# One vision layer on eight cores: four reorderings in TensorE's program, and one cast moved to ScalarE

## The chip, the cores and the metric

The kernel runs on one Trainium2 chip, on all 8 of its cores at once. Each core works on one image of the batch of 8 and has no traffic with the others. The time of a run is that of the slowest core, in device microseconds (us). A profiled execution records every instruction of every core; all rows below are of its slowest core, core 6, unless another is named.

The engines are named as in the profile: PE is TensorE's matmul, PEld its weight load, DVE is VectorE, ACT is ScalarE, POOL is GpSimd, SP issues the DMAs.

## What is computed

For each image of 3 x 64 x 64 pixels the reference makes 256 tokens of 192 features, runs one attention layer and one quantised feed-forward layer on them, in fp32:

```python
outs = [_level(x, idx, W, b, p, GP) for idx, W, b, p in Ws]      # patches of 1, 2, 4 pixels, 64 features each
outs = [outs[0]] + [_interp_linear(o, n_tokens) for o in outs[1:]]   # 64 and 16 tokens spread to 256
h = jnp.concatenate(outs, axis=-1) @ Wf.T + bf
# attention, 12 heads of 16 features, on the layer norm of h
attn = softmax(einsum('bhqd,bhkd->bhqk', q * SCALING, k) + 1.0)
h = h + einsum('bhqk,bhkd->bhqd', attn, v) @ w_out.T + b_out
# feed-forward, 768 hidden features, weights and activations rounded to int8 steps
y = gelu(_layernorm(h) @ quant(W1).T + b1)
h = h + fq(fq(y, s_gelu) @ quant(W2).T + b2, s_out)
```

`_level` gathers pixels by an index list (a Hilbert curve) and multiplies groups of 16 by W.

## The kernel before

Each engine has its own program, written out in order by hand; semaphores join them. PSUM has 8 banks; `plan(bank, stage)` fixes ahead of time which stage uses which bank in which order. On TensorE `claim(stage)` waits until the last user of the bank has freed it, `filled` marks the bank as full, other engines wait for that with `take`, mark it as read with `free`, and `read` waits for that mark. An engine executes its program strictly in order, so what stands behind a waiting instruction waits too.

The stages, with the lines that the profile names:

- Gather of pixels. Products with one-hot rows (L354) pick rows, VectorE narrows them by predicated copies (L832), ScalarE copies the result out (`G`, L642, a helper that makes every plain copy).
- Tokens. The patches of 2 and 4 pixels are turned (L383, L384). `R` is a 128 x 192 matrix in a bank: a first product with the pixel weights and biases (L386), then the products of the 2-pixel level (o1, four products, L390, into R by L407) and the 4-pixel level (o2, sixteen products, L395, into R by L409). ScalarE adds the biases between (`o1w` L694, `o2w` L700). The pixels of each half of the tokens are turned (`pixels_turned`, L402) and placed beside the interpolation weights (`place`, L642). The product with R (L415) gives `h`, for two halves t of 128 tokens.
- `keep_clock(n, bank)` (L342) makes n products of 512 columns whose result nobody reads. Below they are called dummies. There are twelve at the start, two among the gathers, one ahead of `h`, ten while the first norm is computed and six while the second is, with two more behind it.
- Norm, turn and projection. VectorE makes the norm; the features are turned (L422, L423) and projected (L437 to L445) with fp32r operands, split into high and low parts. In the profile fp32r products appear as one record, fp32 products as two.
- Attention, by pairs of heads. Step T of nine steps: `spread_heads` (L457) puts the queries and keys of a pair into one bank, ScalarE copies them (`Q1`, then two key copies into `KK`). `row_scores` (L489) make scores whose row maxima VectorE takes (`shift`, L980), `shift_queries` (L467) and VectorE's sum (`QS`, L994) fold them into the queries, `scores` (L499) make them transposed, ScalarE takes the exponentials (L766; L770 for the last head, in two halves), `weigh` (L517) multiplies with the values. `weigh` works on four heads at a time, one in each strip of 32 columns of the array; `weigh(g, t)` does half t of the keys.
- Tail. `turn(g)` (L541) transposes the sums of four heads, VectorE divides by the denominators (`normalise_heads`, L986, L987), `heads_turned` (L584) transposes back (128 features as oTA, the last 64 as oTD), ScalarE copies, `project_out` (L589) multiplies by the output weights into the banks `out` of both halves t, where a product of the identity with `hidb` (the residual and the bias, added up on POOL, L320) was put first (L598, L602). `weigh_last` (L532) is `weigh` for the last four heads, both halves.
- Feed-forward. Up-products (L621 to L625), gelu on ScalarE (L787) for six tiles f, rounding to int8 (VectorE L1033, POOL L332 for tiles 1 and 3, ScalarE L791 for tile 5), cast of int8 to bf16 on VectorE (L1043), down-products (L636) in the order of `DOWN_ORDER`, output rounding (L1045, L795), and the sum with the residual (L1049).

The order of the tail before, which the change rewrites: `turn(0)`, second half of `weigh` for group 1, last `scores`, `turn(1)`, first residual, `weigh_last`, `heads_turned` oTA, second residual, `turn(2)`, `project_out` of oTA for both t, `heads_turned` oTD, `project_out` of oTD for both t.

## Time and profile before

| | us |
|---|---|
| three runs | 61.25, 61.77, 61.45 |
| median | 61.45 |
| the profiled execution, its own time | 61.27 |
| its slowest core's span (core 6) | 59.5 |

| core | 0 | 1 | 2 | 3 | 4 | 5 | 6 | 7 |
|---|---|---|---|---|---|---|---|---|
| span, us | 59.0 | 59.2 | 58.3 | 58.5 | 58.0 | 59.4 | 59.5 | 58.4 |
| mean granted clock | 0.971 | 0.986 | 1.000 | 0.985 | 0.985 | 0.971 | 0.956 | 1.000 |

The span runs from the first to the last instruction of a core. The granted clock is the share of TensorE's full clock that it was allowed, over the span; it also counts the end of the span, when TensorE has nothing left to do. Over the span of core 6 PE was busy for 85%, DVE for 71%, ACT for 59% and POOL for 38%. Matmuls are pipelined, so two records can overlap, and a busy share near 100% is not full use of the array.

### The profile page before, as it was taken

The numbers are of one execution on the slowest core, as the hardware profiler recorded it, in microseconds if no ns is written. First come the engines' busy times: TensorE is split into PE (matmuls) and PEld (weight loads), VectorE is DVE, ScalarE is ACT, GpSimd is POOL, SyncE is SP. The second block draws the span as 40 slices with busy tenths as digits, with TensorE's granted clock in tenths as the row PEclk, the third lists the DMA queues.
The fourth block names the chain that finished last, engine by engine and source line by source line (L and its number), as shares of the span: only waits on it lengthen the run. The fifth ranks groups of instructions, "written<-read, shape, count | busy, mean of one in ns | idle before, by whom it ended". The sixth has DMA issues, their size and how long they took to land.

```text
span 59.5 us, 1242 instructions; the slowest of 8 cores (58.0 to 59.5 us)
## 1 busy us (share of the span) xinstructions
PE 50.7 (85%) x420; PEld 35.9 (60%) x422; DVE 42.4 (71%) x128; ACT 35.2 (59%) x91; POOL 22.6 (38%) x35
## 2 busy tenths in 40 slices
PE   0999799998969988989999999999999684999500
PEld 0333389986675348969798768674766523498200
DVE  3406999999946959997898698795615496559750
ACT  5304179318941961779888995945532889399110
POOL 6950069999980000000040915999200000029100
PEclk9999999999965799999999999999999999999985
DMA  0499898999830000000000000000000000000003
GB/s 0 93 345 260 260 281 261 344 351 286 302 132 0 0 6 6 0 0 0 11 0 0 0 0 0 0 0 11 0 0 0 0 0 0 0 0 0 0 24 109
DMA packets 1157, 4.58 MB, mean 77 GB/s; under 512 B 128, under 2 KB 384, under 8 KB 1024
## 3 DMA queue, kind: packets, MB, share of 16 engines
q1 hardware_dynamic: 1152, 4.51, 25.0%
q8 instruction: 3, 0.05, 0.4%
q14 instruction: 2, 0.02, 0.1%
HBM read 4.32 MB, written 0.20 MB: 76 GB/s over the span
## 4 chain that ended last, share of the span: by engine, by line
PE 65%; DVE 12%; DMA 7%; ACT 6%; issue 5%; DVEq 1%
PE ps L354 9%; PE ps L499 7%; DMA early<-in_cst 7%; PE ps L489 6%; PE ps L342 6%; PE ps L457 5%; PE ps L517 4%; PE ps L467 3%; PE ps L415 2%; PE ps L589 2%; ACT gel L787 2%; PE ps L532 2%; DVE qg L1043 2%; PE ps L395 1%; DVE gel L1033 1%
## 5 line engine op out<-in xcount | busy, mean ns | idle before, releaser
L342 PE MATMUL ps<-busy 128*128 128x512 bf16 x31 | 10.8, 505 | 1.5 <-DVE busy L808 1.5
L980 DVE TENSOR_REDUCE shift<-ps 128x2 fp32r<-128x512 f32 x12 | 7.7, 682 | 0.3 <-PE ps L489 0.3
L342 PEld LDWEIGHTS ps<-busy 128*128 128x128 bf16 x33 | 3.9, 122 | 6.5 <-issue 4.0
L766 ACT ACTIVATE prob<-ps 128x512 f32<-128x512 f32 x11 | 6.0, 596 | 2.4 <-PE ps L499 2.2
L314 POOL TENSOR_TENSOR V<-V,qkv 128x192 f32<-128x192 f32 x2 | 1.2, 598 | 14.6 <-ACT V L642 14.6
L354 PEld LDWEIGHTS ps<-xp,pick_row 128*128 128x128 bf16 x126 | 5.5, 98 | 1.4 <-DVE xp L842 1.1
L332 POOL TENSOR_SCALAR gel<-gel,scal 128x256 int8<-128x256 f32 x2 | 2.1, 1052 | 11.1 <-ACT gel L787 11.1
L832 DVE COPY_PREDICATED ps<-upper,ps 128x96 f32<-128x96 int32 (+4 forms) x24 | 6.2, 320 | 0.1
L354 PE MATMUL ps<-xp,pick_row 128*128 128x96 bf16 x126 | 5.7, 206 | 0.3 <-DVE xp L842 0.3
L294 POOL TENSOR_SCALAR pick_row<-low,early 128x512 bf16<-128x512 uint8 x2 | 3.7, 1848 | 4.1 <-DVE low L815 4.1
L489 PE MATMUL ps<-KK,Q 128*128 128x256 f32 x24 | 4.4, 301 | 0.3 <-ACT KK L642 0.3
L642 ACT ACTIVATE KK<-ps 64x256 fp32r<-64x256 f32 x12 | 4.5, 374 | 0.1
L499 PE MATMUL ps<-QS,KK 128*128 128x256 f32 x24 | 4.4, 306 | 0.0
L994 DVE TENSOR_TENSOR QS<-ps,Q 128x256 fp32r<-128x256 f32 x6 | 2.5, 425 | 2.2 <-PE ps L467 2.1
L499 PEld LDWEIGHTS ps<-QS,KK 128*128 128x128 f32 x24 | 3.2, 188 | 1.3 <-DVE QS L994 1.2
L457 PE MATMUL ps<-HL,spread 96*128 96x256 f32 (+1 forms) x24 | 4.0, 294 | 0.0
L325 POOL TENSOR_SCALAR ffn<-ffn,scal 128x768 f32<-128x768 f32 (+1 forms) x3 | 3.0, 1021 | 1.9 <-DVE scal L967 1.9
L489 PEld LDWEIGHTS ps<-KK,Q 128*128 128x128 f32 x24 | 3.3, 190 | 0.6 <-ACT KK L642 0.5
L888 DVE TENSOR_REDUCE rawmax<-ffn 128x1 f32<-128x512 f32 (+1 forms) x6 | 3.6, 611 | 0.0
L457 PEld LDWEIGHTS ps<-HL,spread 96*128 96x128 f32 (+1 forms) x24 | 3.2, 190 | 0.5 <-issue 0.4
L642 ACT ACTIVATE Q<-ps 128x256 fp32r<-128x256 f32 x6 | 2.3, 385 | 1.4 <-PE ps L457 1.4
L787 ACT ACTIVATE gel<-ps,owt 128x256 f32<-128x256 f32 x6 | 2.3, 484 | 1.1 <-PE ps L625 1.1
(169 smaller groups left out, 117.1 us busy)
## 6 DMA issues: line engine op xcount, KB each, us to landing
ffn<-in_ffn SPq DMA_DIRECT2D x1, 1344.0 KB, 14.5
tok<-in_tok SPq DMA_DIRECT2D x1, 865.0 KB, 8.8
qkv<-in_qkv SPq DMA_DIRECT2D x1, 674.0 KB, 10.6
low<-in_low SPq DMA_DIRECT2D x1, 512.0 KB, 5.5
early<-in_cst SPq DMA_DIRECT2D x1, 432.0 KB, 4.1
owt<-in_owt SPq DMA_DIRECT2D x1, 388.0 KB, 14.9
out<-yb SPq DMA_DIRECT2D x2, 96.0 KB, 1.7
```

The source lines that it names most:

```text
L294: gp.tensor_scalar(pick_row[:, first * P:end * P], low0[:, (first - FIRST0) * P:(end - FIRST0) * P], cst[:, C_ID_ROW:C_ID_ROW + 1], None, ...
L342: mm(ps[:, bank, :], busy[:, 0:P], busy[:], start=True, stop=True)
L354: last = mm(o[:, (n - first) * P:(n - first) * P + XW], pick_row[:, n * P:(n + 1) * P], xp[:, part, level * XW:(level + 1) * XW], start=(p ...
L457: last = mm(ok, spread[0:rows, k, part, i].rearrange("p h b d -> p (h b d)"), HL[0:rows, n, part, :], start=(part == 0), stop=(part == 1))
L489: last = mm(o[:, t * N:(t + 1) * N], Q1[:, s, t * P:(t + 1) * P], KK[:, s, j, :], start=True, stop=True)
L499: last = mm(o[:, t * N:(t + 1) * N], KK[:, s, j, t * P:(t + 1) * P], QS[:, s, :], start=True, stop=True)
L642: copy = lambda o, i: nc.scalar.activation(o, i, ACT.Copy)
L766: ins = nc.scalar.activation(prob[:, n % 8], i, ACT.Exp, scale=DH ** -0.5)
L787: free(nc.scalar.activation(gel[:, f, :], i[:, 0:N], ACT.Gelu, bias=owt[:, O_B1 + f:O_B1 + f + 1]), "up", f)
L832: v.copy_predicated(i[:, :, 0:w], upper[:, level, first:end].unsqueeze(2).to_broadcast([P, end - first, w]), i[:, :, w:2 * w]).then_inc(na ...
L888: v.tensor_reduce(rawmax[:, k, n:n + 1], weights[:, n * w:(n + 1) * w], axis=AX.X, op=ALU.max, apply_absolute_value=True).then_inc(absmax, 1)
L980: free(v.tensor_reduce(shift[:, s % 2, :, c], i.rearrange("p (t k) -> p t k", t=TT), axis=AX.X, op=ALU.max, negate=True), "rows", s, j)
```

## The change

Four places of the program differ; the arithmetic is the same but for the residual, which is now added in two fp32r parts.

- R's products. o2's sixteen products come ahead of o1's four, its bias pass on ScalarE ahead of that of o1 and of the gathers of batches 7 and 8, its product into R ahead of the first turn of pixels and o1's behind it. One dummy stands ahead of R's first product, one between R's last product and the second turn. ScalarE places the first half's pixels behind the gathers of batches 9 and 10.
- First queries. For the first pair of heads the queries go to bank 4 and the keys to bank 0, and ScalarE copies the queries as soon as bank 4 is full.
- Tail. The last `scores` come ahead of the second half of `weigh` for group 1. `weigh_last` comes first of all behind the loop, then `turn(1)`, residual, `turn(2)`, residual, `heads_turned` oTA, `project_out` of oTA for t = 0, `heads_turned` oTD, `project_out` of oTA for t = 1, `project_out` of oTD. Inside `weigh_last` three heads come before the fourth. POOL splits `hidb` into a high and a low fp32r part, and each residual is two fp32r products.
- Last cast. The int8 tile 3 is cast to bf16 by ScalarE, and its down-products come last.

```diff
+            if s == 0:
+                plan(4, "q0")
...
+            pool.wait_ge(hidb_ready, 1)
+            gp.tensor_copy(hbh[:], hidb[:]).then_inc(hidb_ready, 1)
+            pool.wait_ge(hidb_ready, 2)
+            gp.tensor_tensor(hbl[:], hidb[:], hbh[:].bitcast(F32), ALU.subtract).then_inc(hidb_ready, 1)
...
             oR = claim("R")
+            keep_clock(1, 3)
             mm(oR[:, 0:D], tok[0:E + 1, T_L0:T_L0 + P], tok[0:E + 1, T_WF:T_WF + D], start=True, stop=False)
             read(pe, "t21")
+            o = claim("o2")
+            for g in range(G2):
+                last = mm(o[0:E, 0:N2], tok[0:K2, T_W2 + g * E:T_W2 + (g + 1) * E],
+                          t2T[:, g * N2:(g + 1) * N2], start=(g == 0), stop=(g == G2 - 1))
+            filled(last, "o2")
             o = claim("o1")
...
-            o = claim("o2")
...
+            read(pe, "o2")
+            mm(oR[N1:P, 0:D], o2w[:], tok[0:E, T_WF + 2 * D:T_WF + 3 * D], start=False, stop=True)
             pixels_turned(0)
             read(pe, "o1")
-            mm(oR[0:N1, 0:D], o1w[:], tok[0:E, T_WF + D:T_WF + 2 * D], start=False, stop=True)
-            read(pe, "o2")
-            filled(mm(oR[N1:P, 0:D], o2w[:], tok[0:E, T_WF + 2 * D:T_WF + 3 * D], start=False, stop=True), "R")
+            filled(mm(oR[0:N1, 0:D], o1w[:], tok[0:E, T_WF + D:T_WF + 2 * D], start=False, stop=True), "R")
+            keep_clock(1, 2)
             pixels_turned(1)
             keep_clock(CLOCK_TURN, 2)
...
-                    ok = o[:, k * N:(k + 1) * N]
+                    ok = (claim("q0") if s == k == 0 else o)[:, k * N:(k + 1) * N]
...
+                    if s == k == 0:
+                        filled(last, "q0")
...
-                for pair in (((0, 0), (1, 0), (0, 1), (1, 1)), ((2, 0), (2, 1), (3, 0), (3, 1))):
...
+                for j, t in ((0, 0), (1, 0), (2, 0), (0, 1), (1, 1), (2, 1), (3, 0), (3, 1)):
...
                 if T == STEPS - 2:
                     turn(0)
-                    weigh(WEIGH_AT[T - 1], 1)
                 s = T - LAG_SCORES
                 if 0 <= s < PAIRS:
                     scores(s)
+                if T == STEPS - 2:
+                    weigh(WEIGH_AT[T - 1], 1)
...
+            def residual_in(t):
+                mm(outs[t], id_r[:], hbh[:, t, :], start=True, stop=False)
+                mm(outs[t], id_r[:], hbl[:, t, :], start=False, stop=False)
...
+            weigh_last()
             turn(1)
             outs = [claim("out", t)[:, 0:D] for t in range(TT)]
-            pe.wait_ge(hidb_ready, 1)
-            mm(outs[0], ident, hidb[:, 0, :], start=True, stop=False)
-            weigh_last()
+            pe.wait_ge(hidb_ready, 3)
+            residual_in(0)
+            turn(2)
+            residual_in(1)
             read(pe, "o", 1)
             heads_turned("oTA", 0, P)
-            mm(outs[1], ident, hidb[:, 1, :], start=True, stop=False)
-            turn(2)
             read(pe, "oTA")
-            project_out(0, P)
+            project_out(0, P, 0)
             read(pe, "o", 2)
             heads_turned("oTD", 1, E)
+            project_out(0, P, 1)
             read(pe, "oTD")
             pe.wait_ge(heads_zero, 1)
-            project_out(1, P)
+            for t in range(TT):
+                project_out(1, P, t)
...
-            free(nc.scalar.activation(o1w[:], take(act, "o1")[0:E, 0:N1], ACT.Identity,
-                                      bias=tok[0:E, T_B1:T_B1 + 1]), "o1")
+            act.wait_ge(zeros, 1)
+            free(nc.scalar.activation(o2w[:, P - N1 - N2:P - N1], take(act, "o2")[0:E, 0:N2], ACT.Identity,
+                                      bias=tok[0:E, T_B:T_B + 1]), "o2")
             act.wait_ge(narrowed[7], LEVELS)
             pixels_gathered(7)
             pixels_gathered(8)
...
+            free(nc.scalar.activation(o1w[:], take(act, "o1")[0:E, 0:N1], ACT.Identity,
+                                      bias=tok[0:E, T_B1:T_B1 + 1]), "o1")
...
-            place(0)
             act.wait_ge(narrowed[9], LEVELS)
             pixels_gathered(9)
             pixels_gathered(10)
+            place(0)
             free(copy(R[:], take(act, "R")[:, 0:D]), "R")
...
+                    if T == 0:
+                        free(copy(Q1[:, T], take(act, "q0")[:, 0:N]), "q0")
                     i = take(act, "qk", T)
-                    copy(Q1[:, T], i[:, 0:N])
+                    if T:
+                        copy(Q1[:, T], i[:, 0:N])
...
+            act.wait_ge(in8_by_pool, 2)
+            copy(qg[:, 3, :], gel8[:, 3, :]).then_inc(in_bf16_by_scalar, 1)
...
-QUANT_STEPS = ((0, 0), (1, 0), (0, 2), (1, 2), (1, 1), (0, 4), (1, 4), (1, 3), (1, 5))
-DOWN_ORDER = [f for step, f in QUANT_STEPS if step == 1]
+QUANT_STEPS = ((0, 0), (1, 0), (0, 2), (1, 2), (1, 1), (0, 4), (1, 4), (1, 5))
+
+DOWN_ORDER = [f for step, f in QUANT_STEPS if step == 1] + [3]
```

## Rows read from the trace of the kernel before

**Rows 1.** By windows, core 1, then core 6; behind five engines' busy time PEclk.
```profile
17.00:18.00 1.00, 0.77 (x6) 0.40 (x4) 1.00 (x2) 0.75 (x5) 1.00 (x2) 1.00 0.17 65
...
17.00:18.00 1.00, 0.84 (x3) 0.93 (x4) 0.08 (x1) 0.24 (x1) 0.63 (x3) 0.50 0.16 65
```

**Rows 2.** Chain that ended last, core 2: start us, us, what.
```profile
17.05 0.80 PE ps L415 x4
17.85 2.16 PE ps L342 x10
...
21.28 0.33 PE ps L437
```

**Rows 3.** The same chain, core 6.
```profile
17.16 1.48 PE ps L415 x4
...
22.55 0.33 PE ps L437
```

**Rows 4.** Timeline, core 2, PE: start us, us, instruction [idle before, releaser].
```profile
14.07 0.42 PE L390 MATMUL ps<-t1T,tok 96*64 96x64 f32 x4 [0.29 <-ACT t1T L642]
14.32 1.06 PE L395 MATMUL ps<-t2T,tok 96*64 96x16 f32 x16
...
15.53 0.54 PE L407 MATMUL ps<-tok,o1w 64*64 64x192 f32 x2
15.80 0.54 PE L409 MATMUL ps<-tok,o2w 64*64 64x192 f32 x2
```

**Rows 5.** Timeline, core 2, ACT.
```profile
15.47 0.27 ACT L700 ACTIVATE o2w<-ps,tok 64x16 f32<-64x16 f32 x1
...
16.37 0.33 ACT L642 ACTIVATE R<-ps 128x192 f32<-128x192 f32 x1
```

**Rows 6.** Timeline, core 6, start of the heads, PE and ACT.
```profile
25.04 1.27 PE L457 MATMUL ps<-HL,spread 96*128 96x256 f32 x8
...
25.87 0.38 ACT L642 ACTIVATE Q<-ps 128x256 fp32r<-128x256 f32 x1 [0.39 <-PE ps L457]
26.15 0.77 ACT L642 ACTIVATE KK<-ps 64x256 fp32r<-64x256 f32 x2
```

**Rows 7.** Timeline, core 6, tail of the heads, PE.
```profile
41.70 0.74 PE L499 MATMUL ps<-QS,KK 128*128 128x256 f32 x4
...
42.59 0.49 PE L598 MATMUL ps<-hidb,tok 128*128 128x192 f32 x2
43.01 1.20 PE L532 MATMUL ps<-prob,V 128*32 128x256 f32 x16
44.15 0.44 PE L584 MATMUL ps<-tok,oN 128*128 128x128 f32 x2
...
44.75 0.44 PE L541 MATMUL ps<-tok,osum 128*128 128x128 f32 x2
45.06 0.92 PE L589 MATMUL ps<-owt,oT 128*128 128x192 f32 x4
45.81 0.41 PE L584 MATMUL ps<-tok,oN 128*64 128x128 f32 x2
46.69 0.92 PE L589 MATMUL ps<-owt,oT 128*128 128x192 f32 x4 [0.47 <-ACT oT L642]
```

**Rows 8.** Timeline, core 6, tail of the heads, DVE and ACT.
```profile
41.00 0.42 DVE L994 TENSOR_TENSOR QS<-ps,Q 128x256 fp32r<-128x256 f32 x1 [0.57 <-PE ps L467]
...
42.73 0.65 ACT L770 ACTIVATE prob<-ps 128x256 f32<-128x256 f32 x2
...
44.62 0.39 ACT L642 ACTIVATE oT<-ps 128x256 f32<-128x256 f32 x1
```

**Rows 9.** Timeline, core 6, POOL.
```profile
36.30 3.00 POOL L325 TENSOR_SCALAR ffn<-ffn,scal 128x768 f32<-128x768 f32 x3 [1.91 <-DVE scal L967]
```

**Rows 10.** Timeline, core 6, end of the feed-forward, POOL and DVE.
```profile
53.12 2.10 POOL L332 TENSOR_SCALAR gel<-gel,scal 128x256 int8<-128x256 f32 x2 [11.10 <-ACT gel L787]
...
54.95 0.81 DVE L1043 CAST qg<-gel 128x256 bf16<-128x256 int8 x3
```

More of the change, by code:

```diff
@@ L392, in _ @@
             filled(last, "o1")
-            o = claim("o2")
-            for g in range(G2):
-                last = mm(o[0:E, 0:N2], tok[0:K2, T_W2 + g * E:T_W2 + (g + 1) * E],
-                          t2T[:, g * N2:(g + 1) * N2], start=(g == 0), stop=(g == G2 - 1))
-            filled(last, "o2")
             def pixels_turned(t):
@@ L524, in weigh_last @@
                 claim("pv", 2)
-                for pair in (((0, 0), (1, 0), (0, 1), (1, 1)), ((2, 0), (2, 1), (3, 0), (3, 1))):
-                    for j, t in pair:
-                        n = 8 + j
-                        if n == HEADS - 1 and t == 0:
-                            pe.wait_ge(last_head_begun, 1)
-                        else:
-                            read(pe, "scores", n // 2, n % 2)
-                        last = mm(ps[32 * j:32 * j + 32, PV_BANK[2], 0:N], V[:, t, n, :], prob[:, n % 8, t, :],
-                                  start=(t == 0), stop=(t == TT - 1))
+                for j, t in ((0, 0), (1, 0), (2, 0), (0, 1), (1, 1), (2, 1), (3, 0), (3, 1)):
+                    n = 8 + j
+                    if n == HEADS - 1 and t == 0:
+                        pe.wait_ge(last_head_begun, 1)
+                    else:
+                        read(pe, "scores", n // 2, n % 2)
+                    last = mm(ps[32 * j:32 * j + 32, PV_BANK[2], 0:N], V[:, t, n, :], prob[:, n % 8, t, :],
+                              start=(t == 0), stop=(t == TT - 1))
                 filled(last, "pv", 2)
@@ L585, in heads_turned, with project_out @@
                 filled(last, stage)
-            def project_out(c, rows):
-                for t in range(TT):
-                    last = mm(outs[t], oT[0:rows, c, t * P:(t + 1) * P], owt[0:rows, O_WO + c * D:O_WO + (c + 1) * D],
-                              start=False, stop=(c == 1))
-                    if c == 1:
-                        filled(last, "out", t)
+            def residual_in(t):
+                mm(outs[t], id_r[:], hbh[:, t, :], start=True, stop=False)
+                mm(outs[t], id_r[:], hbl[:, t, :], start=False, stop=False)
+            def project_out(c, rows, t):
+                last = mm(outs[t], oT[0:rows, c, t * P:(t + 1) * P], owt[0:rows, O_WO + c * D:O_WO + (c + 1) * D],
+                          start=False, stop=(c == 1))
+                if c == 1:
+                    filled(last, "out", t)
+            weigh_last()
             turn(1)
             outs = [claim("out", t)[:, 0:D] for t in range(TT)]
-            pe.wait_ge(hidb_ready, 1)
-            mm(outs[0], ident, hidb[:, 0, :], start=True, stop=False)
-            weigh_last()
+            pe.wait_ge(hidb_ready, 3)
+            residual_in(0)
+            turn(2)
+            residual_in(1)
             read(pe, "o", 1)
             heads_turned("oTA", 0, P)
-            mm(outs[1], ident, hidb[:, 1, :], start=True, stop=False)
-            turn(2)
             read(pe, "oTA")
-            project_out(0, P)
+            project_out(0, P, 0)
             read(pe, "o", 2)
             heads_turned("oTD", 1, E)
+            project_out(0, P, 1)
             read(pe, "oTD")
             pe.wait_ge(heads_zero, 1)
-            project_out(1, P)
+            for t in range(TT):
+                project_out(1, P, t)
             keep_clock(CLOCK_NORM2)
@@ L698, in _ @@
             pixels_gathered(8)
-            act.wait_ge(zeros, 1)
-            free(nc.scalar.activation(o2w[:, P - N1 - N2:P - N1], take(act, "o2")[0:E, 0:N2], ACT.Identity,
-                                      bias=tok[0:E, T_B:T_B + 1]), "o2")
+            free(nc.scalar.activation(o1w[:], take(act, "o1")[0:E, 0:N1], ACT.Identity,
+                                      bias=tok[0:E, T_B1:T_B1 + 1]), "o1")
             def place(t):
                 free(copy(L[N1:N1 + F0, t * P:(t + 1) * P], take(act, "g0T", t)[0:F0, 0:P]), "g0T", t)
-            place(0)
             act.wait_ge(narrowed[9], LEVELS)
```

7 lines of the change are left out of this document (6 added, 1 removed).

## The prediction

> **What bounds the kernel now.** I read the spans and clocks of the cores first (the table), because the time is that of the slowest of eight. The slowest core is not a fixed one: core 6 (59.5 us) shows a granted TensorE clock of 0.50 between 17 and 18 us, and core 1 (59.2 us) keeps 1.00 there and is nearly as late [rows 1]. 0.50 is the lower of the two levels, 1.2 GHz. Cores 0 and 5 have low mean clocks too, so I count three fallen cores of eight. Before the fall TensorE had done the small products of the image levels, with idle gaps between them, in the same order in all cores. From the first product for `h` (L415) to the first projection (L437) a core at full clock takes 21.28 - 17.05 = 4.23 us and core 6 takes 22.55 - 17.16 = 5.39 us, so a fall costs about 1.16 us [rows 2, 3]. Next I read the chain that ended last, stage by stage. From 25 to 46 us it is TensorE almost without a gap, so what is cut from TensorE's order there, or put into it, goes to the end one for one. The last 10 us are a chain through all engines.
>
> So four places are to be priced: R's products (before 17 us, TensorE and ScalarE in turn), the first queries (25 us), the tail of attention (41 to 47 us), and the last int8 cast (55 us).
>
> **Part 1, R's products.** In core 2, at full clock, the four o1 products begin at 14.07 and the sixteen o2 products at 14.32, which take 1.06 us; the two products into R begin at 15.53 and 15.80, and the second ends at 15.80 + 0.54 = 16.34, whereupon ScalarE copies R from 16.37 to 16.70 [rows 4, 5]. With o2 first, its sixteen products can start between 14.07 and 14.32 (they need a bank whose gather ends about then); I take 14.21, so they end at 15.27 and o1's near 15.5. ScalarE's bias pass o2w (0.27) then ends near 15.57, against 15.47 + 0.27 = 15.74 before. But it now stands in front of two gathers and of o1w, which I put at 16.05. TensorE does the o2 product from 15.62, then the turn of the first pixels, then the o1 product. In the rows before, the two products lie partly over each other: the second begins 0.27 after the first, though each lasts 0.54, and both are done in 0.81 us [rows 4]. Apart, with a turn of about 0.2 between, o1's product begins near 16.2 and R is full at 16.75, 0.41 later than before, and copied at 17.11. The products for `h` stood behind a dummy and a placed tile before, not behind R alone, so not all of the 0.41 reaches them. Two new dummies go in front of them, of 2.16 / 10 = 0.22 us each at full clock [rows 2]. The first lies in the wait for the turned patches (0.29 idle ahead of 14.07) and costs nothing under that cover, its 0.22 without it. The second lies in the wait for R's copy (0.33). Bounds for `h`: 0 (R's delay hidden) and +0.41 (all of it seen). I take the middle, **+0.2**, as the copy of R and the order of TensorE come out within 0.1 of each other.
> The overlap of the two products speaks against the change, as the rows show it. The Trainium skill (TensorEngine Tiling, section Tiling Modes, Key Properties) says that different tiles of the array work in parallel and that a change of the tiling mode drains the engine first; by that rule the pair, pulled apart by a full-width turn, loses its overlap and pays two more drains, which would put this part at its upper end and the sum at +0.63.
>
> **Part 2, the first queries.** Eight products, those of the first two pairs, run from 25.04 to 26.31; ScalarE's copy Q1 waits until the first four are done and starts at 25.87, the first key copy at 26.15, 0.28 later [rows 6]. With the queries in a bank of their own, Q1 needs only the first two products and can start near 25.5. The key copy then starts when its own products are done, which is what Q1 waited for: 25.87. TensorE's first row scores wait for that copy, so they come 0.28 earlier, just as TensorE is through with the second pair. After that the loop is TensorE's own chain: **-0.28** at the end; bounds -0.28 and 0 (if the row maxima on VectorE, which follow, could not start sooner).
>
> **Part 3, the tail.** Times in core 6. Before, while VectorE adds the shift to the last queries (QS, 41.00 to 41.42), TensorE does a half of `weigh`; the last scores follow at 41.70; while ScalarE takes the exponentials of the last head, TensorE does `turn(1)` and the first residual; `weigh_last` starts at 43.01 [rows 7, 8]. After the change the scores wait for QS: they start at 41.48, 0.22 earlier, with TensorE idle for about 0.3. The exponentials move by the same 0.22: the first half of the last head's, which ended near 43.1 (the pair runs from 42.73 for 0.65), ends at 42.89. The half `weigh` now fills the wait, from 42.15. Three of the four strips of `weigh_last` could run from 42.6; the fourth waits for that half, until 42.94, and the next full-width product comes 0.99 behind it, as before (43.16, by the same reckoning, to 44.15): at 43.92. Then `turn(1)`, 0.31 (44.75 to 45.06), the first residual, 0.22 (two fp32r products of about 0.11, for one fp32 product of 0.33: two passes, 0.49 with the overlap of 0.16), ScalarE's copy of the last sums, `turn(2)` at 44.53 and the second residual. At 45.02 comes `heads_turned` for the first 128 features; it also waits for VectorE's normalising of a turn that ended at 44.36, and 0.62 lay between those two before (45.19 to 45.81), so this is just ready. So far the order has lost about 0.3: the idle before the scores and the fourth strip's lag of 0.33, less 0.22 in the residuals and a drain of 0.1.
> Now comes a new wait. Before, between `heads_turned` and the projection that reads ScalarE's copy of it, TensorE had the second residual and `turn(2)`, and the copy (44.62, 0.39) was hidden under them. Now nothing stands there: the transposes end at 45.46, the copy at 45.89, and the projection starts at 45.94. Its first half takes a bit over half of the 0.75 (45.06 to 45.81), so the second `heads_turned` comes at 46.37, against 45.81. The other half moves behind it, under ScalarE's next copy, and costs nothing. The last projection starts 0.88 behind the second `heads_turned`, as before (45.81 to 46.69): at 47.24, **+0.55**. Bounds: -0.22 (only the earlier exponentials reach the end) and +0.7 (one of these copies later by half its length). I stay with the sum, as each link has a row. The two POOL passes that make the high and low parts of the sum with the bias cost nothing: POOL sat idle for 1.91 us just there, waiting for the scale [rows 9]. The rounding of twice to three times their columns took 1.0 us in the mean there, so two take 2.0 at most; without that cover they would delay weights that are wanted 10 us later, still nothing.
>
> **Part 4, the last cast.** VectorE's three last casts run from 54.95 to 55.76; the second of them waits for POOL's int8 tile (53.12 + 2.10 = 55.22) [rows 10]. Without it VectorE's last cast ends near 55.56. ScalarE's cast starts at about 55.28 and takes between 0.27 (a third of those casts' 0.81) and 0.65 (two exponentials of that size), near 0.39 as a copy of 256 columns does [rows 8], so the last product is released near 55.72 instead of 55.82. Some of that is lost as ScalarE is slower to start: **-0.05**, bounds -0.2 and +0.15.
>
> **Sum.** +0.2 - 0.28 + 0.55 - 0.05 = +0.42. The profiled execution took 61.27 and its slowest core 59.5, so 1.77 lies around the span. 61.27 + 0.42 = 61.69; the median of the three runs is 0.18 above that execution, which gives 61.87. About 1% (0.61 us) is what a measurement of this kernel can tell from no change.
>
> **Rivals.** (a) The clock stays up: with dummies among the small products no core falls at 16 us. Then core 1 is the bound, which had no fall to lose: 59.2 + 0.42 + 1.77 = 61.39. For it: ten dummies fill the first norm's wait, and core 1 shows 1.00 around it. Against it: only one of the two new ones lies among the small products, and TensorE still idles there for ScalarE. The Trainium skill (TensorE: Matmul & The Clock Gate, Part 1) says that the half clock is the default and that activity releases it, which is this case. Its gain depends on the slowest core at full clock; were the latest one as early as core 3 (58.5), it would be 60.7.
> (b) Slower: the falls remain, and the new dummies lie in the path of the fallen cores. There a dummy takes twice 0.22, and the new one and the old one around the second turn are no longer covered by R's copy. Part 1 is then +0.55 and the sum +0.77: 62.22. It decides where the clock falls before R's last product. Against it: the ten dummies of the norm, of which fewer then run at half clock, give a part back.
> (c) Faster: the tail loses nothing, since the sums of the last heads come 0.22 earlier and the way from them was a chain through ScalarE and VectorE anyway. Part 3 is -0.2 and the sum -0.33: 61.12, and 60.8 where (a) holds as well. For it: before, the 0.62 from `turn(2)` to the second `heads_turned` is VectorE's work, and TensorE's own order takes no longer. Against it: the new order puts the projection, which must wait for a copy, ahead of the second `heads_turned`.
>
> **Chances.** Forecast 0.40, (a) 0.25, (b) 0.20, (c) 0.15. Over 62.06 lie a quarter of the forecast and nearly all of (b): 0.28. Under 60.84 lie most of (c) and a fifth of (a): 0.17. Within 1%: 0.55. The range runs from (c) with the clock kept, 60.9 with a little less than its full gain, to the upper bounds of parts 1 and 3 (+0.21 and +0.15) and the first dummy uncovered (+0.22) on the forecast: 62.45.
>
> **What would show it.** Right: in the profile after, `weigh_last` stands ahead of both turns, TensorE is idle for about 0.5 us between the first `heads_turned` and the projection and for about 0.3 ahead of the last scores; the first row scores come 0.3 sooner after the projections; some cores still show 0.50 around 17 us. Wrong: granted clocks of 1.00 at 17 us in all cores, or no more time than before from the last scores to the last projection (41.70 to 46.69, 4.99 us; I expect 5.76 from a start 0.22 earlier). I would be most wrong if the fall of the clock, and not the orders, made up the difference.

## The result and the profile after

The changed kernel is slower: 62.72 us (median of 4 runs, 62.23 to 63.20) against 61.42 us for the kernel before beside it (4 runs, 61.25 to 61.77). The ratio is 1.0173 [1.0096, 1.0249]; it leaves disturbed runs out, so it is smaller than the ratio of these medians. The prediction said 61.87 us with 62.45 as the upper end. The sign of its sum was right, and the time lies 0.27 us above its range.

The profiled execution took 62.44 us, 1.17 more than the one of before (61.27). Its slowest core is core 5 (60.7 us), which shows the lower clock level, as cores 0 and 2 do. Windows of core 1 and of core 5, with the same columns as [rows 1]:

```profile
core 1: us, PE busy (x) PEld busy (x) DVE busy (x) ACT busy (x) POOL busy (x), PEclk, DMA share, GB/s
...
17.00:18.00 1.00, 1.00 (x6) 0.60 (x5) 0.03 (x2) 0.58 (x2) 0.58 (x3) 1.00 0.28 112
18.00:19.00 1.00, 1.00 (x6) 0.56 (x6) 0.93 (x4) 0.09 (x1) 0.00 (x0) 1.00 0.00 0
...
core 5: us, PE busy (x) PEld busy (x) DVE busy (x) ACT busy (x) POOL busy (x), PEclk, DMA share, GB/s
...
17.00:18.00 1.00, 1.00 (x6) 0.45 (x6) 0.43 (x1) 0.70 (x3) 0.99 (x3) 0.88 0.27 106
18.00:19.00 1.00, 1.00 (x5) 1.00 (x5) 0.18 (x1) 0.09 (x1) 0.00 (x0) 0.50 0.00 0
```

Core 1 keeps 1.00; core 5 falls to the lower level at the end of the first of these windows. Three cores of eight fell, as before, and five did not. That allows a cleaner comparison than the spans do: cut each core's execution at the same instructions, and average the cores that kept 1.00 there, and separately those that fell. Each core's cuts are start times of instructions in its trace. The count starts at TensorE's turn of the 4-pixel patches (the "first turn"), as cores reach it up to 1.3 us apart, before and after alike.

| us, mean of cores | first turn to first projection | to first row scores | to last scores | to last output projection | to last down-product | to the end | sum |
|---|---|---|---|---|---|---|---|
| before, 5 cores at full clock | 8.23 | 4.01 | 15.14 | 4.99 | 9.23 | 3.60 | 45.20 |
| after, 5 cores at full clock | 8.77 | 3.80 | 14.91 | 5.70 | 9.19 | 3.63 | 46.01 |
| before, 3 fallen cores | 9.27 | 4.02 | 15.13 | 4.99 | 9.23 | 3.59 | 46.22 |
| after, 3 fallen cores | 9.98 | 3.79 | 14.92 | 5.70 | 9.19 | 3.58 | 47.18 |

The four parts of the change can be read off: R's products +0.54 at full clock; first queries -0.21; tail -0.23 + 0.71 = +0.48; last cast -0.04. Together that is +0.77 at full clock (the sums differ by 0.81), and the sums of the fallen cores differ by 0.96. In these the first stage grew by 0.71, but from three cores each, which did not fall at the same place: before, two fell about 3.0 us behind their first turn and took 9.19 and 9.16, and one fell 3.6 behind and took 9.45; after, they fell 3.8 to 4.3 behind and took 9.95 to 10.01. Between the latest fallers there is 0.56, about what the cores at full clock show. The two slowest cores, 6 before and 5 after, differ by 1.2: 0.82 in this sum and 0.36 in when they reach the first turn (13.10 and 13.46), which differs as much between the cores of either kernel.

**R's products.** Timeline of core 1 at full clock, PE, then ACT (start us, us, instruction, idle before and what ended it). It answers to [rows 4] and [rows 5]; both cores reach the first turn within 0.01 us of each other, so times can be compared as they stand. The rows count records, two for each fp32 product: x16 for o2 are eight products, x4 for o1 are two, by the program, and not the sixteen and four that were named ahead of the change.

```profile
13.28 0.38 PE L350 MATMUL ps<-busy 128*128 128x512 bf16 x1
...
14.20 1.08 PE L399 MATMUL ps<-t2T,tok 96*64 96x16 f32 x16 [0.22 <-ACT G L663]
15.13 0.42 PE L404 MATMUL ps<-t1T,tok 96*64 96x64 f32 x4
15.72 0.54 PE L415 MATMUL ps<-tok,o2w 64*64 64x192 f32 x2 [0.17 <-ACT o2w L716]
16.18 0.29 PE L411 MATMUL ps<-tok,G 128*48 128x128 f32 x1
16.41 0.54 PE L418 MATMUL ps<-tok,o1w 64*64 64x192 f32 x2
16.88 0.39 PE L350 MATMUL ps<-busy 128*128 128x512 bf16 x1
...
17.43 0.96 PE L425 MATMUL ps<-R,tok 128*128 128x192 f32 x4
```

```profile
15.40 0.27 ACT L716 ACTIVATE o2w<-ps,tok 64x16 f32<-64x16 f32 x1 [0.20 <-PE ps L399]
15.57 0.22 ACT L663 ACTIVATE G<-ps 128x12 f32<-128x12 f32 x2
15.69 0.30 ACT L721 ACTIVATE o1w<-ps,tok 64x64 f32<-64x64 f32 x1
...
16.98 0.33 ACT L663 ACTIVATE R<-ps 128x192 f32<-128x192 f32 x1 [0.20 <-PE ps L418]
```

The two products into R began 0.27 apart before; now they begin 0.69 apart with a turn between. R's copy ends at 16.98 + 0.33 = 17.31, against 16.70. The first product for `h` starts at 17.43, against 16.89 before (by its start in the timeline; the chain of [rows 2] lists it from 17.05, where the dummy ahead of it ends). ScalarE has nothing to do from 16.78, where it has placed the first pixels, to 16.98: it waits for the o1 product.

**The tail.** Timeline of core 6 (at full clock here), PE, answering to [rows 7]; this core starts 0.74 later than core 6 did before, so only distances count:

```profile
40.63 0.41 PE L553 MATMUL ps<-tok,osum 128*128 128x128 f32 x2
41.31 0.74 PE L512 MATMUL ps<-QS,KK 128*128 128x256 f32 x4 [0.27 <-DVE QS L1020]
41.97 0.64 PE L530 MATMUL ps<-prob,V 128*32 128x256 f32 x8
42.43 1.39 PE L544 MATMUL ps<-prob,V 128*32 128x256 f32 x16
43.75 0.44 PE L553 MATMUL ps<-tok,osum 128*128 128x128 f32 x2
...
44.84 0.42 PE L597 MATMUL ps<-tok,oN 128*128 128x128 f32 x2
45.73 0.59 PE L605 MATMUL ps<-owt,oT 128*128 128x192 f32 x2 [0.47 <-ACT oT L663]
46.16 0.38 PE L597 MATMUL ps<-tok,oN 128*64 128x128 f32 x2
46.38 1.54 PE L605 MATMUL ps<-owt,oT 128*128 128x192 f32 x6
```

TensorE idles 0.27 ahead of the last scores and 0.47 behind the first `heads_turned` (L597), where it waits for ScalarE's copy (45.30 to 45.68). From the last scores to the last projection there are 5.70 us, 0.71 more than the 4.99 of before. The last row of L605 holds six records, of three fp32 products: the second half of the first projection, then both halves of the last one, which starts 0.85 behind the second `heads_turned` (47.01 and 46.16).

**Queries and cast.** Core 6, ACT at the start of the heads [rows 6]:

```profile
25.70 0.38 ACT L663 ACTIVATE Q<-ps 128x256 fp32r<-128x256 f32 x1 [0.17 <-PE ps L468]
25.98 0.77 ACT L663 ACTIVATE KK<-ps 64x256 fp32r<-64x256 f32 x2
```

The products they wait for start at 25.19, so the first key copy comes 0.79 behind them; before it was 26.15 - 25.04 = 1.11. And core 6 at the end of the feed-forward, POOL and ACT [rows 10]:

```profile
53.44 2.10 POOL L340 TENSOR_SCALAR gel<-gel,scal 128x256 int8<-128x256 f32 x2 [11.54 <-ACT gel L811]
```

```profile
55.58 0.42 ACT L663 ACTIVATE qg<-gel 128x256 bf16<-128x256 int8 x1 [0.23 <-POOL gel L340]
```

ScalarE starts its cast 0.04 behind POOL and takes 0.42.

**How often cores fall.** Every run lists the mean granted clock of each core. A core that shows the lower level for some 3 us has a mean of 0.972 or less (core 2 after), so I count core-executions (one core in one run) under 0.98. In the kernel before there were 255 of 664 (38%, over all its runs in this study); in the changed one 15 of 32 (47%), and together with experiments 2 and 4 below, which have the same stage of R, 96 of 200 (48%). This is no rise that can be told from chance: the runs of before show 35, 38 and 41% on the three chips of the experiments, and the kernels below that keep the old order without dummies 36 to 49%. What lies well outside can be told: 66 and 72%, and 0 to 19%.

A few cores fell for longer, to a mean under 0.95: none of the 664 of before, but 14 of 280 in the kernels with the changed order of R's products (1 of them here, in the run of 63.20 us, and 4, 4 and 5 in experiments 2, 3 and 4), and one each in experiments 1 and 8. The one that a trace shows (experiment 4, core 7) keeps 0.50 from 17 to 23 us and takes 11.53 us to the first projection, against 8.77 at full clock. Why they stayed down is not shown.

### The profile page after: what moved, and what is told of

It reads as the page before. It is cut to its first block, busy times and chain, and to the rows that moved or that the text cites. A ratio compares the mean times of both kernels' runs of the same rounds, so it can differ in the third digit from the quotient of the medians.

```text
span 60.7 us, 1249 instructions; the slowest of 8 cores (58.6 to 60.7 us)
## 1 busy us (share of the span) xinstructions
PE 50.7 (84%) x424; PEld 36.2 (60%) x424; DVE 42.3 (70%) x127; ACT 35.6 (59%) x92; POOL 24.1 (40%) x37
## 4 chain that ended last, share of the span: by engine, by line
PE 62%; DVE 12%; DMA 10%; ACT 5%; issue 4%; SPq 1%; DVEq 1%; ACTq 0%
DMA low<-in_low 10%; PE ps L512 7%; PE ps L362 7%; PE ps L350 6%; PE ps L502 6%; PE ps L468 5%; PE ps L530 4%; PE ps L480 3%; PE ps L425 2%; ACT gel L811 2%; PE ps L544 2%; PE ps L605 2%; PE ps L399 2%; DVE qg L1069 2%; DVE gel L1059 1%
## 5 line engine op out<-in xcount | busy, mean ns | idle before, releaser
L920 DVE BATCH_NORM_STATS2 stats<-ps 128x6 f32<-128x192 f32 x4 | 1.4, 366 | 3.3 <-PE ps L425 1.7
```

## The experiments

Two theories went into them. One: the orders cost what the table says, and falls are as frequent as before. The other: it is the falls, which depend on what TensorE is given around 13 to 17 us, and the dummies or the new order of R's products change their number. Times below are medians beside the runs of the kernel before on the same chip; the chips differ (61.96 and 61.66 before), so ratios compare better than times. The diffs are cut to the lines that matter, with `...` for what is left out. "Sum" is the last column of the table above, for cores at full clock unless another is said.

**1. R's stage put back in the changed kernel** (o1 ahead of o2, both products behind the first turn, no new dummies; everything else as changed).

```diff
-            keep_clock(1, 3)
...
-            read(pe, "o2")
-            mm(oR[N1:P, 0:D], o2w[:], ...)
             pixels_turned(0)
             read(pe, "o1")
-            filled(mm(oR[0:N1, 0:D], o1w[:], ...), "R")
-            keep_clock(1, 2)
+            mm(oR[0:N1, 0:D], o1w[:], ...)
+            read(pe, "o2")
+            filled(mm(oR[N1:P, 0:D], o2w[:], ...), "R")
...
```

> The changed kernel with R's products, their bias passes, the placing and the two dummies put back as they were; queries, tail and cast stay changed. Theory (the three orders add up, in cores at full clock +0.54 from R's products, -0.22 from the queries, +0.50 from the tail, -0.03 from the cast; the falls of the clock come as often with and without the dummies): from the first turn of patches to the first projection product 8.23 us again (8.77 changed), the run 0.5 to 0.7 us below the changed kernel, near 61.7. Rival (the dummies and the new order hold the clock up in some cores and so give part of their cost back): more cores fall than in the changed kernel and the run gains under 0.3. Rival (the tail is all of the loss): the run stays at 62.3 to 62.7.

Measured: 62.33 us against 61.96 before, ratio 1.0053 [0.9943, 1.0164]. First turn to first projection 8.22, sum 45.42: 0.59 under the changed kernel, nearly all of it in this stage (-0.55). Falls in 34 of 80 (42%). The time is above the expected 61.7, and the interval is too wide to show the gain by itself (1.0173 for the changed kernel); the stage shows it.

**2. The tail put back in the changed kernel** (old `weigh_last`, old order, one fp32 residual product for two fp32r ones).

```diff
...
-            weigh_last()
             turn(1)
-            pe.wait_ge(hidb_ready, 3)
-            residual_in(0)
-            turn(2)
-            residual_in(1)
+            pe.wait_ge(hidb_ready, 1)
+            mm(outs[0], ident, hidb[:, 0, :], start=True, stop=False)
+            weigh_last()
...
+            mm(outs[1], ident, hidb[:, 1, :], start=True, stop=False)
+            turn(2)
...
```

> The changed kernel with the whole tail of attention put back (last scores behind the half of weigh, turns and first residual ahead of weigh_last, fp32 residual, no split on POOL); R's products, queries and cast stay changed. Theory (the new wait for the copy ahead of the projection and the idle ahead of the last scores cost 0.50): from the first row scores to the last projection 20.12 us again (20.62 changed), the run 0.5 below the changed kernel, near 61.9. Rival (the tail's loss is hidden behind something else that ends later): less than 0.2 gained.

Measured: 62.41 against 61.96, ratio 1.0034 [0.9983, 1.0085]. The two stages of the tail are 15.14 and 4.99 again, the sum 45.49 (-0.52). So parts 1 and 3 are each worth about half a microsecond, and they add up: with both taken back (experiment 5) the sum is 44.94, and 46.01 - 0.59 - 0.52 makes 44.90.

**3. The changed kernel without its two new dummies.**

```diff
-            keep_clock(1, 3)
...
-            keep_clock(1, 2)
```

> The changed kernel without its two new dummies, all orders as changed. Theory (the dummy behind R's last product holds up the second turn, the tile that ScalarE places after it and so the second product for h; the one ahead of R's first product is hidden): from the first turn of patches to the first projection product 8.77 becomes about 8.55 in cores at full clock, the run 0.2 lower, near 62.1; the falls of the clock stay as frequent, about four cores in ten. Rival (the dummies keep the clock up): more cores fall and the run is no faster or slower than the changed kernel. Rival (the order alone is the loss): 8.77 stays.

Measured: 63.01 against 61.96, ratio 1.0177 [1.0015, 1.0340]. First turn to first projection is 8.70 and not the expected 8.55, so the dummies cost 0.07 of the 0.54 and the order 0.47. But without them 53 of 80 core-executions fell (66%), against 48% with them, and the run is no faster, as the first rival had it: the order alone makes falls more frequent, and the dummies take a part of that back.

**4. The tail mended: the second `heads_turned` ahead of the wait for the first copy.**

```diff
-            read(pe, "oTA")
-            project_out(0, P, 0)
             read(pe, "o", 2)
             heads_turned("oTD", 1, E)
+            read(pe, "oTA")
+            project_out(0, P, 0)
             project_out(0, P, 1)
```

> The changed kernel with the second heads_turned moved ahead of the wait for the first copy and of both projections of the first 128 features; nothing else. Theory (TensorE waits 0.47 for a copy in front of a transpose whose data is already there): the last projection starts 0.4 us earlier after the first row scores (20.62 becomes about 20.2), the run 0.4 lower, near 61.9. Rival (VectorE's second normalising is what the second heads_turned waits for, so the order costs nothing): no gain. Rival (the idle ahead of the last scores makes up the loss): under 0.15 gained.

Measured: last scores to last projection 5.17 for 5.70, from there to the last down-product 9.08 for 9.19, sum 45.34 (-0.67). Core 1, PE, then ACT:

```profile
44.17 0.42 PE L597 MATMUL ps<-tok,oN 128*128 128x128 f32 x2
44.76 0.41 PE L597 MATMUL ps<-tok,oN 128*64 128x128 f32 x2 [0.17 <-DVE oN L1013]
45.06 1.57 PE L605 MATMUL ps<-owt,oT 128*128 128x192 f32 x8
```

```profile
44.63 0.38 ACT L663 ACTIVATE oT<-ps 128x256 f32<-128x256 f32 x1 [0.99 <-PE ps L597]
45.20 0.38 ACT L663 ACTIVATE oT<-ps 64x256 f32<-64x256 f32 x1 [0.19 <-PE ps L597]
```

The wait of 0.47 ahead of L605 is gone: the second turn stands there, and the first copy runs beside it. All eight records of the projections follow in one row, as the second copy is hidden behind the first four. So the loss in the tail was that wait, and the rest of its new order is better than before: -0.23 + 0.18 - 0.11 = -0.16 with it. The median hardly shows this (62.64 against 61.96): 49 of 88 core-executions fell (56%), and in five of the eleven runs the slowest core is one that fell for longer (a mean of about 0.938). The ratio does show it: 1.0008 [0.9948, 1.0068], against 1.0173 for the changed kernel. A fallen core is 1.2 us longer in the changed kernel and on average 1.5 in this one, and the time is that of the slowest of eight.

**5. The kernel before with the new queries and the new cast alone** (parts 2 and 4).

```diff
...
+                    ok = (claim("q0") if s == k == 0 else o)[:, k * N:(k + 1) * N]
...
+            act.wait_ge(in8_by_pool, 2)
+            copy(qg[:, 3, :], gel8[:, 3, :]).then_inc(in_bf16_by_scalar, 1)
```

> The kernel before with only two of the four parts: the first queries in a bank of their own, and the last cast on ScalarE. Theory (parts add up): from the first projection product to the first row scores 3.80 us (4.01 before), from the last projection of attention to the last down-product 9.19 (9.23 before), all other stretches as before; a core at full clock 0.25 us below before, the falls of the clock as often as before (four in ten cores), the run about 0.25 lower. Rival (the loop behind the row scores has its own clock, set by VectorE, and takes the gain back): the last scores stay 15.14 + 0.2 behind.

Measured: 61.20 against 61.66, ratio 0.9933 [0.9864, 1.0003]; projection to row scores 3.79, sum 44.94 (-0.26 against before), as expected. Falls in 39 of 80 (49%); the interval of the ratio still includes 1.

**6. The same with the mended tail** (all of part 3, and the swap of experiment 4).

```diff
...
+            weigh_last()
             turn(1)
+            residual_in(0)
+            turn(2)
+            residual_in(1)
...
+            heads_turned("oTD", 1, E)
+            read(pe, "oTA")
...
```

> The kernel before with the queries, the cast and the tail of the change, the tail with the second heads_turned ahead of the wait for the first copy; R's products as before. Theory (parts add up: -0.21 queries, -0.04 cast, and the mended tail is 0.05 shorter up to the last projection and 0.1 behind it): a core at full clock at 44.80 from the first turn of patches to its end (45.20 before), the run 0.4 below before, 0.6%. Rival (the split on POOL or the earlier scores make a new bound): 45.2 or more.

Measured: 61.13 against 61.66, ratio 0.9946 [0.9896, 0.9997]; sum 44.82, falls in 23 of 64 (36%). By the sum of experiment 5 and the -0.16 of experiment 4 it should have been 44.78.

**7. The kernel before with both dummies, nothing else.** The first stands ahead of R's first product, the second ahead of the second pixel turn, as in the change; the order is the old one.

```diff
             oR = claim("R")
+            keep_clock(1, 3)
...
             filled(mm(oR[N1:P, 0:D], o2w[:], ...), "R")
+            keep_clock(1, 2)
             pixels_turned(1)
```

> The kernel before with the two new dummies alone, in the old order: one ahead of R's first product, one behind R's last product, ahead of the second turn. Theory (each lies in a wait of TensorE: 0.29 ahead of the o1 products, 0.23 ahead of the second turn; dummies make the fall rarer, as the changed kernel without them fell in 66% of its cores and with them in 48%): a core at full clock as before or at most 0.1 later (8.23 to 8.33 from the first turn of patches to the first projection), and clearly fewer than the 38% of cores fallen before, near 25%; the run 0 to 0.4 lower. Rival (the dummies do nothing for the clock, the difference was chance): 35 to 45% of the cores fall and the run is the same.

Measured: 61.03 against 61.66 (60.32 to 62.50, 4 runs), ratio 0.9824 [0.9754, 0.9895]. First turn to first projection is 8.22 to 8.24 in the eight cores of the profile, 8.23 in the mean as before: here both dummies lie wholly in waits. 1 of 32 core-executions fell (3%, against 38%), far fewer than the 25% expected; four runs are few, but experiment 12 repeats it. The same dummies leave 47% of falls in the changed kernel, so it takes the old order for them to keep the clock.

**8. The kernel before with the turn of the first pixels between R's two products**, no dummies, o1 first as before.

```diff
-            pixels_turned(0)
             read(pe, "o1")
             mm(oR[0:N1, 0:D], o1w[:], ...)
+            pixels_turned(0)
             read(pe, "o2")
```

> The kernel before with one move: the turn of the first pixels stands between R's two products instead of ahead of them. Theory (the two products, in different quarters of the array, overlap when adjacent, and a full-width turn between them costs the overlap of 0.16 and two more changes between narrow and full-width products of about 0.1 each): R's last product ends 0.25 to 0.35 later, from the first turn of patches to the first projection 8.4 to 8.5 (8.23 before). Rival (what made R late in the changed kernel is the order of the sixteen and the four products and of the bias passes): 8.2 to 8.3.

Measured: 62.15 against 61.66, ratio 1.0071 [1.0039, 1.0102]. Falls in 58 of 80 (72%), and in all eight cores of the profiled execution, so that the expected 8.4 to 8.5 us at full clock cannot be read. PE in core 1:

```profile
15.27 0.54 PE L406 MATMUL ps<-tok,o1w 64*64 64x192 f32 x2
15.74 0.29 PE L402 MATMUL ps<-tok,G 128*48 128x128 f32 x1
15.96 0.54 PE L409 MATMUL ps<-tok,o2w 64*64 64x192 f32 x2
16.87 0.38 PE L402 MATMUL ps<-tok,G 128*48 128x128 f32 x1 [0.37 <-ACT G L642]
```

The products begin 0.69 apart, as in the changed kernel, and the second ends 15.96 + 0.54 - 12.88 = 3.62 behind the first turn, against 16.34 - 13.05 = 3.29 before: pulling the pair apart costs 0.33. Behind it TensorE idles 0.37 (before 0.23), and the clock falls around there: the window from 16 to 17 us shows 0.74, the next two 0.50. So one turn in another place, with what it delays on ScalarE, is enough to raise the falls from 38% to 72%.

**9. and 10. Each dummy alone in the kernel before**: the first line added in 9, the second in 10.

```diff
             oR = claim("R")
+            keep_clock(1, 3)
...
+            keep_clock(1, 2)
             pixels_turned(1)
```

> The kernel before with the first of the two new dummies alone, ahead of R's first product. Theory (any of the two between the patches' turn and the products for h lifts most starts out of the fall): falls between those with none (37% of cores) and with both (3%), near 15%; at full clock 8.23 to the first projection. Rival (the second dummy does it, as it stands later in the stretch of small products): 30 to 40% fall.

> The kernel before with the second of the two new dummies alone, behind R's last product, ahead of the second turn. Theory (each dummy helps by about the same): falls near 15% of the cores. Rival (the first does it): 30 to 40% fall; and, if TensorE's wait ahead of the second turn is too short for it, up to 0.1 later to the first projection (8.33 instead of 8.23).

Measured, against 61.66: the first dummy alone 61.61, ratio 0.9894 [0.9824, 0.9964], falls in 15 of 80 (19%); the second alone 61.29, ratio 0.9919 [0.9865, 0.9972], falls in 14 of 80 (17%). The first stage is 8.23 and 8.24. Each more than halves the count of before on this chip (41%), and neither does what both do.

**11. The changed kernel with R's two products side by side again**: the turn of the first pixels behind both, and ScalarE's copy of R ahead of its placing of these pixels.

```diff
-            pixels_turned(0)
             read(pe, "o1")
             filled(mm(oR[0:N1, 0:D], o1w[:], ...), "R")
+            pixels_turned(0)
...
-            place(0)
             free(copy(R[:], take(act, "R")[:, 0:D]), "R")
+            place(0)
             place(1)
```

> The changed kernel with the first turn of pixels behind R's last product, so that R's two products stand side by side again, and with ScalarE copying R ahead of placing the first pixels; o2 still ahead of o1 and both dummies kept. Theory (the turn between the two products makes R late and the clock fall): R's last product ends 0.3 earlier, from the first turn of patches to the first projection 8.4 to 8.55 (8.77 changed), and clearly fewer than the 53% of cores fallen in the kernels with the changed order and dummies, near 25%. Rival (the order of the sixteen and the four products and of the bias passes is what loses): 8.7 or more and half of the cores fallen.

Measured: 62.05 against 61.66, ratio 1.0106 [1.0065, 1.0148]; first turn to first projection 8.68, sum 45.87; falls in 31 of 80 (39%), not the 25% that the theory wanted, and no fewer than before. Only 0.09 of the 0.54 came back, against the 0.2 to 0.4 expected. Core 0 (first turn at 13.02), PE, then ACT:

```profile
15.69 0.54 PE L415 MATMUL ps<-tok,o2w 64*64 64x192 f32 x2 [0.17 <-ACT o2w L716]
16.02 0.54 PE L417 MATMUL ps<-tok,o1w 64*64 64x192 f32 x2
...
17.36 0.89 PE L425 MATMUL ps<-R,tok 128*128 128x192 f32 x4
```

```profile
15.66 0.30 ACT L721 ACTIVATE o1w<-ps,tok 64x64 f32<-64x64 f32 x1
...
16.59 0.33 ACT L663 ACTIVATE R<-ps 128x192 f32<-128x192 f32 x1 [0.50 <-PE ps L417]
16.95 0.46 ACT L663 ACTIVATE tok<-ps 48x128 f32<-48x128 f32 x2
```

R itself came back: its copy ends 16.92 - 13.02 = 3.90 behind the first turn, for 17.31 - 13.04 = 4.27 in the changed kernel and 16.70 - 13.05 = 3.65 before. But ScalarE now places both halves of the pixels behind R (16.95 to 17.41), and by the program the first product for `h` waits for the first half too. So this edit most likely put a new wait where the old one had been; the trace does not name that wait. It still splits R's delay of 0.62: 0.37 from pulling the products apart, and 0.25 from the order of the small products. The latter has its place in these rows: ScalarE's second bias pass (now o1w) ends 15.96 - 13.02 = 2.94 behind the first turn; before, the second one (o2w) ended at 15.74 - 13.05 = 2.69.

**12. Everything but the new order**: the old order of R's products, both dummies, new queries, new cast, mended tail. Against experiment 6:

```diff
+            keep_clock(1, 3)
...
+            keep_clock(1, 2)
```

> The changed kernel with R's products, bias passes and placing in the old order, the two new dummies kept at their places in it, and the second heads_turned ahead of the wait for the first copy. Theory (the new order of R's products is what lost; the dummies hold the clock as long as the old order stands; the other parts add up): fewer than 10% of the cores fall, a core at full clock takes 44.8 to 44.9 us from the first turn of patches to its end (45.20 before), the run 0.8 to 1.4 below before, 1.5 to 2.3%. Rival (the few falls with the dummies alone were chance, four runs): 25% or more fall and the run is 0.5 below before.

Measured: **60.11 us** (59.91 to 60.51, 6 runs) against 61.66 before on the same chip, ratio 0.9803 [0.9751, 0.9854]. It beats the kernel before on its own chip, and by its ratio the changed one (1.0173). No core-execution of 48 fell, and the sum is 44.85; both are as expected. TensorE's clock over the 40 slices of the span, first in the page of the changed kernel, then in this one's:

```profile
PEclk9999999999985599999999999999999999999985
```

```profile
PEclk9999999999999999999999999999999999999998
```

A slice is about 1.5 us. The two with 5 in the middle of the first row lie at the lower level; the second row shows none there. The low digits at the end of the rows stand where TensorE has nothing left to do.

## Why the prediction was wrong

**Part 1, the step that failed.** The prediction gave R's products +0.2, with +0.41 as its upper bound. They cost +0.54 at full clock, 0.34 more than the term. Two steps of its working were off. It had R copied at 17.11, and the copy ended at 17.31: the chain lost 0.1 ahead of ScalarE's bias pass (o2w ended at 15.67 for 15.57, the o2 product began at 15.72 for 15.62) and 0.1 more with the turn between the products (the o1 product began at 16.41 for 16.2). And it said that not all of the delay reaches `h`, because a dummy and a placing stood in front of `h` before, and took the middle of 0 and 0.41. In fact nearly all of it came through: 0.54 of 0.62. Before, `h` starts only 0.19 behind the end of R's copy (16.89 and 16.70, core 2), so there was little cover to halve the delay with. The bound of zero rested on no row.

The rows had the right reason in them: the lost overlap of the pair [rows 4]. Experiments 8 and 11 show it as 0.33 and 0.37, each with a turn put between the products or taken out. The rest is the order of the o2 and the o1 products and of their bias passes, 0.25. The first dummy was covered, as the prediction said: TensorE still idles 0.22 behind it for ScalarE, and the o2 products begin at 14.20 (14.21 foretold). Both dummies cost 0.07 (experiment 3).
The rule of the Trainium skill that the prediction weighed (TensorEngine Tiling, section Tiling Modes, Key Properties: a change of the tiling mode drains the engine) put this part at its upper end, and the trace agrees with the direction: 0.69 between starts with a full-width turn between, for 0.27 without. No run here separates a drain from the plain loss of the overlap.

**The clock.** The forecast took falls to be as frequent as before, and gave a quarter to rival (a), that the dummies keep the clock up. In the changed kernel they don't: 47%. But (a) had the right mechanism. The same two dummies bring falls from 38% to 3% in the old order (experiment 7). What the prediction missed is that the order itself is a cause: 66% with the new order and no dummies, 72% with one turn moved.

Rival (b) was seen too, in part. Cores 0 and 2 fell between 16 and 17 us (windows of 0.92 and 0.84, then 0.50), as R's last product ended, and there the two dummies around the second turn lie in the path at twice their 0.22. The chain of core 2 (start us, us, what):

```profile
16.14 0.47 PE ps L418 x2
16.60 0.44 PE ps L350
17.04 0.21 PE ps L411
17.25 0.43 PE ps L350
17.68 1.28 PE ps L425 x4
```

By start times the first `h` product of cores 0 and 2 comes 4.89 and 4.77 behind the first turn instead of 4.38. But the whole stage took no longer in them (9.95 and 9.99) than in core 5 (10.01), which fell later, with `h` at 4.45. So the dummies in the path do not make up the loss.

The Trainium skill (TensorE: Matmul & The Clock Gate, Part 1) says that activity releases the half clock; experiments 7, 9 and 10 agree, with 3%, 19% and 17% of falls for 38% without these dummies, and so does experiment 12, with 0% for the 36% of experiment 6. Experiment 8 has the same products as the kernel before in another order, and 72% fell.

**Parts 2, 3 and 4 held.** Queries: -0.21 for -0.28. Tail: +0.48 for +0.55, with the shape that was foretold, 5.70 us from the last scores to the last projection (5.76 foretold), 0.27 of idle ahead of the scores (0.3), 0.47 ahead of the projection (0.5). Experiment 4 shows that this second wait is the loss. Cast: -0.04 for -0.05. Rival (c), a tail that loses nothing, fell with the wait that spoke against it.

**The sum.** By the profiled executions: +0.42 was predicted. The four terms as measured at full clock make +0.77, which would have given 61.45 + 0.77 = 62.22 us: more than the forecast, but still inside its range. The medians differ by 1.30. So part 1 accounts for 0.34 of the miss, and what carried the time past 62.45 stays open. It can lie in the fallen cores, whose sums differ by 0.96, in their number, in the one core that fell for longer (the run of 63.20), or in which core started late; four runs do not tell these apart.

## What to carry to other kernels

Two products into different parts of the array that run partly over each other are one piece of work: before something is put between them, take the whole overlap as lost, and don't discount a delay by "hidden" unless a row shows the idle time that hides it. When an engine's copy is awaited, look for the next independent work of the waiting engine and put it in front of the wait; one such swap turned a tail from +0.48 into -0.16. And price the clock by counting: over several runs, in how many core-executions it falls, because on eight cores one fallen core sets the time.

## What the hardware showed that was not expected

Where a few small products stand changes how often the clock falls: 38% of core-executions in the old order, 72% with one turn moved by one place, 66% in the changed order without dummies. In the changed kernel TensorE was busy throughout the window from 16 to 17 us (1.00) in core 1, which kept its clock, and in core 0, which lost it there. Two dummies of 0.22 us each, in waits where TensorE had nothing else to do, bring 38% to 3% and cost no time that can be measured in the stage (8.23 us with and without); in the new order they bring 66% to 47%. What in the order makes the difference was not separated further. A fall costs 1.0 us of the sum in the kernel before (46.22 - 45.20) and 1.2 in the changed one (47.18 - 46.01). How early it comes made no loss of its own: in the kernel before the two cores that fell first lost the least (9.19 and 9.16 us in the first stage, 9.45 in the one that fell last), and in the changed kernel all three lost about the same (9.95, 9.99 and 10.01).
